# Spare identity products on TensorE in three waits of a layer kernel on eight cores

**Profiler page.** The page is one execution under the profiler, slowest core; times in us unless marked ns, Lnnn a source line. Parts: engine busy times, 40 slices in busy tenths (PEclk is TensorE's granted clock), DMA queues, the critical chain, the costliest instruction groups (busy, mean ns, idle before and its releaser), DMA issues. The chain is left out here.

```text
span 771.7 us, 16759 instructions; the slowest of 8 cores (759.0 to 771.7 us)
## 1 busy us (share of the span) xinstructions
PE 594.1 (77%) x6028; PEld 360.6 (47%) x6028; DVE 546.1 (71%) x1127; ACT 430.0 (56%) x1180; POOL 270.1 (35%) x287
## 2 busy tenths in 40 slices
PE   4977889999949868886857878767936972553998
PEld 2545578998843322332212443215523221352887
DVE  2976678888835769899896979998563675533733
ACT  1477777777743847665843536553557954432432
POOL 0400011111101179886975969891030000000432
PEclk9979799999979999997968989999875986585999
DMA  7420000000010000000000000000799000000000
GB/s 186 125 84 3 2 4 5 4 5 4 4 46 1 0 0 1 0 0 0 1 1 0 1 0 1 0 1 0 147 306 314 2 1 1 0 0 4 1 2 15
DMA packets 12928, 24.56 MB, mean 32 GB/s; under 512 B 3232, under 2 KB 7840, under 8 KB 12832
## 3 DMA queue, kind: packets, MB, share of 16 engines
q1 hardware_dynamic: 12832, 23.34, 10.6%
HBM read 23.07 MB, written 0.26 MB: 30 GB/s over the span
## 5 line engine op out<-in xcount | busy, mean ns | idle before, releaser
L1146 POOL TENSOR_TENSOR hc<-hh,cb 128x512 f32<-128x512 f32 x126 | 164.5, 1321 | 70.3 <-DVE hh L1292 59.0
L941 PE MATMUL ps_y<-hc,ident 128*128 128x512 f32 x256 | 145.0, 663 | 22.6 <-POOL hc L1146 21.0
L1052 ACT ACTIVATE ps_a<-dt,a_neg 128x512 f32<-128x512 f32 x128 | 87.0, 689 | 48.1 <-DVE hh L1292 47.6
L941 PEld LDWEIGHTS ps_y<-hc,ident 128*128 128x128 f32 x256 | 48.1, 206 | 92.5 <-POOL hc L1146 71.5
L1292 DVE TENSOR_TENSOR_SCAN hh<-ps_a,state,bx 128x512 f32<-128x512 f32 x64 | 77.8, 1264 | 3.4 <-ACT ps_a L1052 3.0
L1292 DVE TENSOR_TENSOR_SCAN hh<-ps_a,bx 128x512 f32<-128x512 f32 x64 | 74.8, 1205 | 7.2 <-ACT ps_a L1052 7.0
L474 POOL TENSOR_TENSOR hf<-og,tc 128x62 f32<-128x62 f32 (+2 forms) x66 | 21.0, 318 | 161.1 <-ACT tc L458 115.9
L1258 DVE TENSOR_TENSOR bx<-uu,ps_r 128x1536 f32<-128x1536 f32 x31 | 54.1, 1745 | 17.7 <-ACT b L1044 17.2
L376 PE MATMUL ps_o<-h,wq 128*128 128x32 f16 (+3 forms) x1216 | 48.5, 178 | 0.0
L1044 ACT ACTIVATE b<-ps_r 128x512 f32<-128x512 f32 x31 | 18.5, 596 | 50.0 <-PE ps_r L856 50.0
L409 PE MATMUL ps_if<-h,wq 128*128 128x64 f16 (+1 forms) x1024 | 41.0, 194 | 5.2 <-DVE h L504 1.1
(11 more groups left out here) (439 smaller groups left out, 1422.2 us busy)
## 6 DMA issues: line engine op xcount, KB each, us to landing
g_h<-in_h1T SPq DMA_DIRECT2D x1, 4096.0 KB, 27.6
g_h<-in_h2T SPq DMA_DIRECT2D x1, 4096.0 KB, 38.6
w_f<-in_w_f SPq DMA_DIRECT2D x2, 1024.0 KB, 14.1
w_ada<-in_w_ada SPq DMA_DIRECT2D x1, 1536.0 KB, 7.2
xT<-in_xT SPq DMA_DIRECT2D x2, 512.0 KB, 9.8
wx<-in_Wx SPq DMA_DIRECT2D x2, 512.0 KB, 11.0
wh<-in_Wh SPq DMA_DIRECT2D x1, 1024.0 KB, 12.5
w_in<-in_w_in SPq DMA_DIRECT2D x1, 1024.0 KB, 8.8
```

Source lines behind the costliest of these rows:

```text
L941: nc.tensor.matmul(ps_y[:, c, :], ident[:, :], hc[:, c, :], start=False, stop=n == DS - 1, skip_group_check=True).then_inc(S["y"], 1)
L1052: nc.scalar.activation(ps_a[:, i % 2, :], dt[:, j, c, :], ACT.Exp, scale=a_neg[:, c, n:n + 1]).then_inc(S["ab"], 1)
L1146: nc.gpsimd.tensor_tensor(hc[:, c, :], hh[:, r % 2, c, :], cb[:, r % 3, :], ALU.mult).then_inc(S["hc"], 1)
```

**Starting point.**

| what | value |
|---|---|
| busy share of the span: TensorE, VectorE, ScalarE | 77%, 71%, 56% |
| mean granted TensorE clock of the eight cores | 0.884 to 0.894 |
| granted clock 527 to 537.9 us, the scan's end | 1.00 |
| granted clock 540 to 544, 544 to 546, 546 to 550 us, first projections | 0.50, 0.67, 1.00 |
| granted clock 630 to 634, 634 to 640, 640 to 642, 642 to 644 us, heads | 0.50, 0.99 to 1.00, 0.72, 0.50 |
| granted clock 650 to 670, 670 to 672, 672 to 684 us, second norm and feed-forward | 0.50, 0.60, 1.00 |
| last VectorE instruction of the scan's stage ends | 537.4 us |
| ScalarE's copy into x_own, start and duration | 636.62, 0.60 us |
| first of the heads' last transposes starts | 639.37 us |

**Task.**

```python
x = x + mamba(lstm(x, cond))                # x is (2, 1024, 256)
x = x + glu_ffn(block(x, t_emb=cond))

def block(x):                               # hyperbolic attention and feed-forward
    ada = t_emb @ w_ada + b_ada             # split into shifts, scales and gates
    xm = expmap0(layer_norm(logmap0(x)) * (1 + sc_msa) + sh_msa)
    q, k, v = heads of plin(xm, w_q), plin(xm, w_k), plin(xm, w_v)
    out_h = expmap0(softmax(q k / sqrt(HD)) v)            # 16 heads of 16
    attn_out = plin(from_heads(out_h), w_o, b_o)          # each head is scaled by its length
    x = mobius_add(x, expmap0(g_msa * logmap0(attn_out)))
    xm = expmap0(layer_norm(logmap0(x)) * (1 + sc_mlp) + sh_mlp)    # the second norm
    ff = plin(plin(xm, w_f1, b_f1), w_f2, b_f2)
    return mobius_add(x, expmap0(g_mlp * logmap0(ff)))
```

**Modification.** At three places TensorE waits for a semaphore of VectorE's v and then multiplies the identity by itself (128 x 128, float32) into a PSUM region that is free: 4 x 8 products behind the scan's last projection, 2 x 12 ahead of the second norm's transposes, and 2 x 10 ahead of the heads' last transposes, there after ScalarE's copy has freed ps_x. Nobody reads the products. The second norm's function serves that norm alone.

```diff
@@ mamba, TensorE
                 project_last()
+                for i in range(TL):
+                    pe.wait_ge(first.S["v"], i + 1)
+                    for n in range(8):
+                        nc.tensor.matmul(ps_y[:, 0, 0:P], ident[:, :], ident[:, :], start=True, stop=True)
@@ norm_modulate, TensorE
+                for b in range(2):
+                    pe.wait_ge(S["v"], b + 1)
+                    for n in range(12):
+                        nc.tensor.matmul(ps[:, 7, 0:P], ident[:, :], ident[:, :], start=True, stop=True)
                 for i in range(tiles):
                     if i % G == 0:
                         pe.wait_ge(S["ready"], i // G + 1)
@@ heads_out, TensorE
                 last.then_inc(S["x_sum"], 1)
+                pe.wait_ge(S["x_own"], 1)
+                for i in range(OT):
+                    pe.wait_ge(S["v"], i + 1)
+                    for n in range(10):
+                        nc.tensor.matmul(ps_x[:, 0:P], ident[:, :], ident[:, :], start=True, stop=True)
                 for i in range(OT):
                     pe.wait_ge(S["ready"], i + 1)
```

**Outcome.** Change in run time: +1.8%.

The changed kernel takes 782.95 us (780.25 to 785.80, six runs), the kernel before 770.14 us in the six runs it is compared with. The ratio is 1.0177, 95% interval 1.0154 to 1.0200: slower by 12.8 us. The profiled execution took 784.80 us; its trace spans 783.0 us on core 6.

What follows compares the result with a forecast made beforehand. The prediction took TensorE to wait at these places for short VectorE and ScalarE chains, then work at half clock. Terms of +1, -1.2 and -1.4 us sum to -1.6 us: 770.3 us, range 766.5 to 773.5.

Steps and rivals of the forecast that it cites:

- +1 us at the scan's end: Scan's end: next stage starts 1.5 to 2 us later, against 1.9 us lost to half clock; net about +1 us.
- -1.2 in the heads: Heads, before the last transposes: 1.5 us to be had in the products with w_o, less 0.3 of delay.
- -1.4 in the second norm: Second norm: transposes 1 to 2.3 us late, then w_f1's products at full clock and shorter transposes; net -1.4 us.
- 32 products at 1.06/8 = 0.13 us take 3.6 to 4.2 us: Scan's end: duration of the added products, ending near 539.3, where the next stage had started at 537.9.
- The wins: Behind the products: w_o's products 1.5 us shorter, w_f1's 7.2 us instead of 9.55, and shorter transposes.
- The clock under the first projections: Half clock from about 541.5 to 545.3, 1.9 us lost; half a chance that the products keep full clock.
- strongest way to the other side: Clock falls anyway and returns later (+3 us), norm's products at half clock cost 2.3 us, only heads gain: about 774 us.

**Why the prediction failed.**

It forecast 770.3 us, within 0.5% of before, from three net terms: +1 us at the scan's end, -1.2 in the heads, -1.4 in the second norm. Measured were 782.95 us, +12.8.

- **Main cause.** The change costs twice. Every core loses 6.7 us to the products' own time (mean of the undisturbed cores 770.4 us against 763.7 before). On top of that a pair of neighbouring cores is held at 0.81 of the full clock, wherever it would be at full clock, for some 150 us behind the scan (548 to 702 us on the slowest core), which makes the pair 9.5 us longer than the others (779.9 against 770.4) and sets the time in all six runs. (The two don't add up to 12.8 because before, too, the slowest core took 3.6 us more than the mean.) Without the products at the scan's end no run of nine had such a pair and the kernel took 771.60 us; with them alone it took 776.93 us, and two runs of four had pairs at the low clock.
- **The step that failed first: "32 products at 1.06/8 = 0.13 us take 3.6 to 4.2 us".** The row of eight records was taken for eight products. A float32 product is two passes, each a record of its own, so the row was four products at 0.23 to 0.27 us. The 32 products took 7.39 us, and the next stage started 5.0 us late, not 1.5 to 2. The same slip sits in the other two terms: 20 products in the heads took 4.7 us and delayed the transposes by 2.8 us on core 1, not 0.3; 24 in the second norm took 8.2 us and made the transposes 3.9 to 5.2 us late, not 1 to 2.3. (At the forecast's own price of 0.13 to 0.26 us the 24 take 3.1 to 6.2 us from 661.4 on and end between 664.5 and 667.6, where it wrote 665.5 to 667.) With half the products at each place, which is the time the forecast had in mind, undisturbed cores took 763.0 us, 0.7 less than before, against the forecast of 1.6 less. So at that price wins and delays about cancel, as forecast, and the price was half of what it is.
- **The wins were sized well.** After the heads' products the work up to the end of w_o's products took 2.9 us instead of 3.9 to 4.7 (forecast 1.5 less). The feed-forward's products took 15.8 instead of 17.8 to 18.6 us, and w_f1's 7.14 us against the 7.2 forecast. These estimates set records against records, so the slip in their number cancels. They are about 4 us together with the shorter transposes, and can't pay for delays of 12 to 13. What is left over is the 6.7 us, but for about 1 us that the other stages gave back.
- **The clock under the first projections.** Half a chance was given to keep it. On six cores it was kept, on two it fell for about 3 us: the first sixteen records took 7.11 us on one core, against 9.00 on the slowest core before. The way from the stage's start to attention was hardly shorter, 52.8 us on average of the six undisturbed cores against 53.2, as TensorE waits there for VectorE's and ScalarE's results (1.74 us for v on core 1). A faster TensorE was worth about half a microsecond.
- **The step that was missing.** The forecast knew two clock levels and asked only whether products would hold the upper one. Its strongest way to the other side ended at 774 us. It did not ask what eight cores at full clock at once would do. This failed even at the price it had in mind: with half the products pairs were held at the low clock in six of nine runs, and the kernel took 773.47 us against 768.97 before. The Trainium skill has the rule ("TensorE: Matmul & The Clock Gate", the note on the peak-current limiter in Part 1): once three cores of a die run dense matmuls, the die is taken to 13/16 of the clock. The level agrees with the 0.81 of these traces. Its "whole die" does not agree with the trace of the changed kernel, where cores 6 and 7 are at 0.81 and cores 4 and 5 of the same die at 1.00; here the measurement decides.
- **What brings the 0.81 clock.** Not the late start alone: the same 5 us of delay made by VectorE left all cores free of it (775.88 us). Not the products by themselves: with all 32 kept and a rest of 5.4 us behind them, in which the clock falls to half, none of eight cores had it on a chip where the changed kernel had it on all eight (one profiled execution of each; the mean clocks of 16 runs with the rest agree). So what the products do is to keep cores at full clock from the scan into the projections; every pair seen at 0.81 there had at least one core that did. It is not enough: four other cores of the changed kernel's first trace did so too and stayed at 1.00. That it is a limit on current is the Trainium skill's word; no run here shows a current. Why a given run picks a given pair is open. How long it stays does not depend on what follows: where its end can be seen, in the LSTM, 0.81 went back to 1.00 after 157 to 161 us with TensorE at work on both sides. Open is also the part of the two other places: with all three a pair was held in six runs of six, with the first alone in two of four.

**What to carry to other kernels.**

Spare products that keep TensorE's clock are worth only what they give back to TensorE-bound work right behind them, and must end before the wait does: count two records for each float32 product, and price them by a row of the same instruction. On eight cores a fall to half clock between two heavy stages can be what keeps the chip from a longer hold at 0.81; a change that fills such a gap is to be judged by the clock of every core, not by the slowest core's trace or by one place. Of three places with the same trick, time each alone: here one of them brought most of the loss.

**What the runs showed of the hardware.**

- A third clock level, 0.81, between 1.00 and 0.50. Behind the scan it came on both cores of a pair within about 1 us of each other, 8 to 12 us after the stage's start, and was seen till about 700 us.
- It lasts about 160 us. In the LSTM, on two other chips, it began at 18 to 21 us and ended at 175 to 181 us, 157 to 161 us later, with TensorE at work before and after. In between, waits bring 0.50, and the work behind them is at 0.81 again.
- Chips differ much: on the chips of the first runs the kernel before shows no pair apart (769 to 770 us), on two others it shows several (789 to 791 us).
- One-column products do not hold the clock: 64 passes without a gap, weight loads included, went from 1.00 to 0.50 on the way and took 10.88 us, against 7.38 us for 64 passes of 128 columns that stayed at full clock. At full clock a pass of either kind takes about 0.115 us.
